# A four-layer convolution program on eight cores: the small map's projection, up-sampling and kernel sums move into the backward scan, and the up-sampling changes engine

**Profile.** The page is one execution under the profiler, slowest core; times in us unless marked ns, Lnnn a source line. Parts: engine busy times, 40 slices in busy tenths (PEclk is TensorE's granted clock), DMA queues, the critical chain, the costliest instruction groups (busy, mean ns, idle before and its releaser), DMA issues. The chain is left out here.

```text
span 1499.0 us, 26524 instructions; the slowest of 8 cores (1473.4 to 1499.0 us)
## 1 busy us (share of the span) xinstructions
PE 1300.1 (87%) x11048; PEld 1123.9 (75%) x11048; DVE 910.1 (61%) x1364; ACT 435.9 (29%) x839; POOL 520.7 (35%) x455
## 2 busy tenths in 40 slices
PE   1987978999979999999999999599767898888886
PEld 1444767888878888889988888255467888788885
DVE  6765868879741010102322323965579999999997
ACT  2144756657542000001000000100034544445431
POOL 3154757641006000001000000855246656666641
PEclk9988989889879999999999999789889999999998
DMA  8499667779540000000000000000000000000000
GB/s 259 103 169 208 127 119 141 138 128 160 106 161 3 1 1 1 1 1 1 1 1 1 1 1 1 0 0 1 1 1 1 1 1 6 1 1 1 6 1 7
DMA packets 69346, 69.82 MB, mean 47 GB/s; under 512 B 21280, under 2 KB 64752, under 8 KB 68585
## 3 DMA queue, kind: packets, MB, share of 16 engines
q1 hardware_dynamic: 53369, 57.49, 18.3%
q0 software_dynamic: 4208, 5.87, 2.5%
q10 hardware_dynamic: 11648, 4.74, 1.5%
HBM read 59.85 MB, written 12.50 MB: 48 GB/s over the span
## 5 line engine op out<-in xcount | busy, mean ns | idle before, releaser
L1233 PE MATMUL ps<-pad,w1T 128*128 128x96 f32 x3420 | 432.0, 281 | 21.8 <-DVE pad L1570 0.2
L1233 PEld LDWEIGHTS ps<-pad,w1T 128*128 128x128 f32 x3420 | 401.7, 194 | 50.7 <-DVE pad L1570 50.5
L1570 DVE SCALAR_TENSOR_TENSOR pad<-ps,pad 128x96 f32<-128x96 f32 x190 | 48.9, 257 | 385.7 <-PE ps L1233 385.7
L1351 PE MATMUL ps<-Fwin,pad 128*128 128x176 f32 x1296 | 231.8, 326 | 43.2 <-DVE wcmT L1770 18.3
L1351 PEld LDWEIGHTS ps<-Fwin,pad 128*128 128x128 f32 x1296 | 200.7, 196 | 61.1 <-DVE wcmT L1770 22.8
L761 POOL TENSOR_TENSOR pad<-pad 128x768 f32<-128x768 f32 x108 | 160.4, 1485 | 134.8 <-PE ps L1336 114.3
L677 POOL TENSOR_TENSOR work<-pad 128x392 f32<-128x392 f32 (+1 forms) x52 | 72.3, 1422 | 241.3 <-DVE pad L1436 241.3
L1030 ACT ACTIVATE pad<-ps 128x384 f32<-128x384 f32 x216 | 94.5, 488 | 130.5 <-PE ps L1336 130.1
L1336 PE MATMUL ps<-cst,pad 128*128 128x128 f32 x693 | 100.1, 281 | 15.2 <-DVE pad L1748 7.9
L1506 DVE TENSOR_REDUCE pad<-ps 128x8 f32<-128x968 f32 x72 | 83.9, 1166 | 39.7 <-PE ps L1149 39.5
L793 ACT ACTIVATE tiny<-tiny 128x1 f32<-128x1 f32 x4 | 0.8, 203 | 361.8 <-DVE tiny L1427 361.8
(11 more groups left out here) (234 smaller groups left out, 1941.5 us busy)
## 6 DMA issues: line engine op xcount, KB each, us to landing
pad<-qparts SPq DMA_DIRECT2D x72, 192.0 KB, 7.3
pad<-values SPq DMA_DIRECT2D x144, 64.3 KB
qparts<-work SPq DMA_DIRECT2D x12, 576.0 KB, 3.9
XG<-in_x SPq DMA_DIRECT2D x4, 1152.0 KB, 11.8
XG<-in_x SPq DMA_DIRECT2D x12, 384.0 KB, 10.4
work<-in_L_conv_feat_s SPq DMA_DIRECT2D x1, 4096.0 KB
work<-kparts SPq DMA_DIRECT2D x36, 108.0 KB, 5.3
pad<-in_qmask POOLq DMA_DIRECT2D x12, 264.0 KB, 5.9
```

Source lines behind the costliest of these rows:

```text
L1233: m = mm(ps[:, bank, 0:W], w1T[:, t, :], rows[:, src, t:t + W], start=False, stop=(t == 8))
L1351: i = mm(ps[:, 3 * (c % 2) + j // 2, 256 * (j % 2):256 * (j % 2) + WINS * CPG], PTS[(2 * c + j // 3) % 4][0:WK, 128 * (j % 3):128 * (j % 3 ...
```

**Starting point.**

| | us |
|---|---|
| median of 3 runs | 1512.23 |
| the three runs | 1510.58, 1512.23, 1551.8 |
| span of the profiled execution, slowest core (core 6) | 1499.0 |
| spans of the eight cores in it | 1473.4 to 1499.0 |
| TensorE busy | 1300.1 (87%) |
| VectorE busy | 910.1 (61%) |
| GpSimd busy | 520.7 (35%) |
| ScalarE busy | 435.9 (29%) |

**Computes.**

```python
x = x + attention(_gn(x), ...)                 # layer 0
x = x + message_pass(_gn(x), ...)              # layer 1
x = x + conv3x3(_gn(x), weight) + bias         # layer 2
x = x + deformable(_gn(x), feat_s, ...)        # layer 3

# layer 1: a scan over the 96 rows, down and then up; each step needs the row before it
def step(carry, old_slice):
    new = relu(conv9(carry, conv_w) * scale + shift) + old_slice
    return (new, new)

# layer 3: the small map feat_s (a 32 x 32 map, after its resizing over batch and channels)
feat_up = jax.image.resize(feat_s, (B, feat_s.shape[1], H, W), method='bilinear')
atten = sigmoid(gap @ w_atten.T)
feat_arm = einsum('bchw,oc->bohw', feat_l * (1.0 + atten), w_fsm)
off_feat = einsum('bchw,oc->bohw', concat([feat_arm, feat_up * 2.0]), w_off)
om = conv3x3(off_feat, w_cm) + b_cm            # offsets and masks of 8 groups x 9 taps
out = deform_conv(feat_up, off_y, off_x, mask, w_dcn, b_dcn)
return relu(out) + feat_arm
```

**Modification.** The projection of the small map (four matrix instructions of 512 columns, in two halves) moves from behind the scan into two messages of its backward half, each ahead of that message's wait for its row. ScalarE takes the two halves out of the accumulators during the scan, and the halving of the offset kernels' sums moves there too. GpSimd does the offset kernels' sums and the whole up-sampling before it waits for the normalised map. Where VectorE had one fused multiply-and-add for each third, GpSimd has a multiplication and an addition. TensorE no longer waits for the projection's copy ahead of layer 2; VectorE waits for the end of the up-sampling ahead of its memset of Y's border.

```diff
@@ GpSimd @@
             kernel_sums([...], w2T).then_inc(S["u2_sums"], 1)
+            g.wait_ge(S["wt_ev"], len(JOBS) + 1)
+            g.wait_ge(S["y_ps"], 2)
+            kernel_sums(w3U, wcmT).then_inc(S["u3_sums"], 1)
+
+            def upsample(src, diff, dst, end):
+
+                nc.gpsimd.tensor_tensor(diff, src(1, FH), src(0, FH - 1), ALU.subtract)
+                nc.gpsimd.tensor_copy(dst(1, end, 3), src(0, FH))
+                nc.gpsimd.tensor_copy(dst(0, 1, 1), src(0, 1))
+                nc.gpsimd.tensor_copy(dst(end - 1, end, 1), src(FH - 1, FH))
+                g.drain()
+                for k in (1, 2):
+                    nc.gpsimd.tensor_scalar(dst(1 + k, end - 1, 3), diff, k / 3.0, None, ALU.mult)
+                g.drain()
+                for k in (1, 2):
+                    i = nc.gpsimd.tensor_tensor(dst(1 + k, end - 1, 3), dst(1 + k, end - 1, 3), src(0, FH - 1),
+                                                ALU.add)
+                return i
+            g.wait_ge(S["y_ev"], 1)
+            upsample(lambda a, b: ys[:, a:b, :], yd[:, 0:FH - 1, :],
+                     lambda a, b, n: yr[:, a:b:n, :], H)
+            g.drain()
+            upsample(lambda a, b: yr[:, :, a:b], cd[:, :, 0:FH - 1],
+                     lambda a, b, n: Y[:, :, a:b:n], W).then_inc(S["y_up"], 1)
 
             g.wait_ge(S["gn_dve_apply"], 3)
...
-            g.wait_ge(S["wt_ev"], len(JOBS) + 1)
-            g.wait_ge(S["y_ps"], 1)
-            kernel_sums(w3U, wcmT).then_inc(S["u3_sums"], 1)
@@ ScalarE @@
             transposed(range(EARLY + W2_JOBS, len(JOBS)))
-            gn_root(2)
-            gn_apply(2, padm[:, 1:H + 1, 1:W + 1])
-
-            act.wait_ge(S["y_ps"], 1)
             for hh in range(2):
+                act.wait_ge(S["y_ps"], hh + 1)
                 i = nc.scalar.activation(ys[...], ps[:, 5 + hh, :], ACT.Copy, scale=2.0)
             i.then_inc(S["y_ev"], 1)
-            gn_root(3)
-
-            act.wait_ge(S["att_ps"], 1)
-            nc.scalar.activation(att, ps[:, 7, 0:1], ACT.Sigmoid).then_inc(S["att_sg"], 1)
             for u in (Fmap[:, 0:864], wextra[:]):
                 act.wait_ge(S["u3_sums"], 1)
                 i = nc.scalar.activation(u, u, ACT.Copy, scale=0.5)
             i.then_inc(S["u3_ready"], 1)
+            gn_root(2)
+            gn_apply(2, padm[:, 1:H + 1, 1:W + 1])
+            gn_root(3)
+
+            act.wait_ge(S["att_ps"], 1)
+            nc.scalar.activation(att, ps[:, 7, 0:1], ACT.Sigmoid).then_inc(S["att_sg"], 1)
@@ TensorE @@
-            def message(k, bank, src, job=None):
+            def message(k, bank, src, job=None, part=None):
                 mm(ps[:, bank, 0:W], shiftd[:], ones[:], start=True, stop=False)
...
+                if part is not None:
+                    project_map(part)
                 pe.wait_ge(S["row_new"], k)
...
+            def project_map(part):
+                if part == 0:
+                    pe.wait_ge(S["wt_ev"], len(JOBS) + 1)
+                m = mm(ps[:, 5 + part, :], sqT[:, 4, :], Fmap[:, 512 * part:512 * part + 512], start=True, stop=True)
+                m.then_inc(S["y_ps"], 1)
...
             for pair in range(LATE_STEPS // 2, (H - 2) // 2):
                 i = pair * 2 + 1
-                message(i + (H - 1), 0, bass.ds(i * -1 + (H - 1), 1))
-                message(i + H, 1, bass.ds(i * -1 + (H - 2), 1))
+                part = 0 if pair == LATE_STEPS // 2 + 1 else None
+                message(i + (H - 1), 0, bass.ds(i * -1 + (H - 1), 1), part=part)
+                part = 1 if pair == LATE_STEPS // 2 + 1 else None
+                message(i + H, 1, bass.ds(i * -1 + (H - 2), 1), part=part)
             gn_mean(2)
-            pe.wait_ge(S["wt_ev"], len(JOBS) + 1)
-            for hh in range(2):
-                m = mm(ps[:, 5 + hh, :], sqT[:, 4, :], Fmap[:, 512 * hh:512 * hh + 512], start=True, stop=True)
-            m.then_inc(S["y_ps"], 1)
 
             pe.wait_ge(S["u2_ready"], 1)
             pe.wait_ge(S["y_ev"], 1)
@@ VectorE @@
             third = 1.0 / 3.0
-            def upsample(src, diff, dst):
-                V.tensor_tensor(diff[:, 0:FH - 1], src[:, 1:FH], src[:, 0:FH - 1], ALU.subtract)
-                V.tensor_copy(dst[:, 1:3 * FH:3], src)
-                V.tensor_copy(dst[:, 0:1], src[:, 0:1])
-                V.tensor_copy(dst[:, 3 * FH - 1:3 * FH], src[:, FH - 1:FH])
-                v.drain()
-                for k in (1, 2):
-                    V.scalar_tensor_tensor(out=dst[:, 1 + k:3 * FH - 1:3], in0=diff[:, 0:FH - 1],
-                                           scalar=k * third, in1=src[:, 0:FH - 1], op0=ALU.mult, op1=ALU.add)
-                v.drain()
-            v.wait_ge(S["y_ev"], 1)
-            upsample(ys, yd, yr)
-            upsample(yr.rearrange("p a b -> p b a"), cd.rearrange("p a b -> p b a"),
-                     Y.rearrange("p a b -> p b a"))
...
+            v.wait_ge(S["y_up"], 1)
             V.memset(YG[:, 0:W], 0.0)
```

More of the change, by code:

```diff
@@ L313, in build_program @@
         row_ps row_new
-        u2_sums u2_ready r2_ready c2_ps c2_x gap_in att_ps att_sg gn_scale y_ps y_ev u3_sums u3_ready r3_ready xg_ready arm_ps arm_added arm_kept
+        u2_sums u2_ready r2_ready c2_ps c2_x gap_in att_ps att_sg gn_scale y_ps y_ev y_up u3_sums u3_ready r3_ready xg_ready arm_ps arm_added arm_kept
         om_ps om_act om_ev omt_ps omt_xy om_sig om_abs coord
```

**Effect.** Run time went up by 1.2%.

| | before | after |
|---|---|---|
| median, us (20 runs each) | 1512.49 | 1530.9 |
| ratio, 95% interval | 1 | 1.012 (1.0091 to 1.0149) |
| span of the profiled execution, slowest core | 1499.0 | 1528.8 |
| spans of the eight cores | 1473.4 to 1499.0 | 1496.2 to 1528.8 |

The kernel became slower by 1.2%, about 18 us. The forecast of 1497.5 us (1490 to 1506) missed.

A forecast was written before the change was run, and what follows sets the result against it. The prediction took the scan's message chain, then layer 2 on TensorE, to bound the kernel. It summed 1512.2 - 18 (layer 2) + 3 (projection in the scan) to 1497.5 us, range 1490 to 1506.

The forecast's parts named there:

- GpSimd's sums in the scan before left messages at 2.6 us: Scan: GpSimd's earlier sums left messages at 2.6 us, of which the eighteen passes take 2.25 us.
- the gain in layer 2: Layer 2: it ends near 1040.9 us instead of 1059, 18 us gained, with one restart of about 2.5 to 4 us remaining.
- The other side named in the forecast: Scan: GpSimd's long strided operations hold memory access VectorE's message addition needs, stretching some 75 steps by 0.25 us, to 1516 us.
- the forecast's share from the gaps: Start of layer 2: with up-sampling gone from VectorE, GpSimd's combinations take about 0.9 us each; gaps and second slow restart go.
- the 2 us of the earlier start: Layer 2's start: TensorE need not wait for the projection's copy, so it starts some 2 us earlier, near 944.5 us.
- The projection in the scan: Scan: four projection instructions of about 0.85 us each, against 0.3 us of slack per message on TensorE, add about 3 us.
- GpSimd's own time: Scan: up-sampling some 24,000 elements at about 1.8 ns takes 40 to 60 us, ending long before the scan's remaining 190 us.

**Why the prediction was wrong.**

The forecast was 1497.5 us, faster than the 1512 us before. The measured time is 1530.9 us, 1.2% slower. Its layer 2 came out, its backward scan did not.

**The cause.** In the backward scan VectorE does three short things per row: it adds the message to the next row (one operand in PSUM, one in SBUF; TensorE waits for it), adds the finished row to x (both operands in SBUF; nobody waits for it), and takes statistics. While GpSimd ran the up-sampling in instructions of up to 9.3 us, the addition to x did not run until GpSimd was done: on core 0 it took 4.36, 3.61 and 13.30 us instead of 0.26, and in the instances beside GpSimd's additions, its subtraction and its copy it ended 0.02 to 0.12 us behind them. Beside GpSimd's multiplications of 9.3 us it ended 7.3 us into them. The next message's addition stood behind it in VectorE's order, and TensorE behind that, once for 9.30 us. The backward scan went from 244.6 to 273.1 us on the median core. Two runs show that it is this: with the second operand of the addition to x read from PSUM and nothing else changed, the scan took 245.7 us beside the same GpSimd work, and the kernel 0.986 of the time before (that kernel adds other data to x, so only its time counts); with GpSimd's up-sampling cut into instructions of under 1 us, on the same elements, the scan again took 245.7 us and the kernel 1493.5 us, 0.987 of the time before.

The Trainium skill, page "SBUF — State Buffer", section "Who interferes with whom", says that a VectorE instruction with two SBUF inputs contends with a GpSimd instruction that reads SBUF, as its second input comes through a read interface that the two engines share, and that one with at most one SBUF input outside the two-port modes does not. The trace agrees in both halves: 13.30 us for the addition with two SBUF operands, 0.24 to 0.26 us for the one that has a PSUM operand.

**The step that failed: "GpSimd's sums in the scan before left messages at 2.6 us", so GpSimd's work in the scan is free.** The rows were right and the inference was not. Those sums were nine instructions of about 0.45 us each, within 4.2 us, in which only one or two of VectorE's additions to x fell, and VectorE is idle for 1.66 us in each message, so a wait for one of them would have been hidden. The up-sampling's long instructions take 2.3 to 9.3 us. The sign was in the same trace of before, on the other side: beside VectorE's up-sampling, whose instructions have two SBUF operands too, GpSimd's eight combinations took 33.42 us where four take 3.67 us when undisturbed. The forecast used this for the gain in layer 2 and did not turn it round for the scan. That VectorE's up-sampling is what slowed them is borne out by the kernel with the up-sampling back on VectorE: the eight took 33.66 us there, and 9.65 us in the changed kernel.

**The other side named in the forecast.** It named memory access held by GpSimd, with 0.25 us on each of 75 messages, ending at 1516 us, as a way that it did not expect. The kind of mechanism was right, the instruction and the size were not: not the addition that TensorE waits for but the one that nobody waits for, and not a little on each message but seven additions of 1.58 us and more, within 48 us. In all, 12 additions of core 0 took 36.7 us together.

**What the forecast had no term for: TensorE's clock in the scan.** On core 0, after TensorE had stood waiting for 2.48 us and 1.72 us (until 748.8 and 753.0 us), its granted clock fell from 1.00 to 0.50, the lower of its two levels (1.2 instead of 2.4 GHz). It was back at 1.00 from 765 to 771 us, and fell again until 809 us, 22 us beyond the last wait. At 0.50 a message takes 4.5 us instead of 2.6. Of core 0's 33.3 us (277.9 - 244.6), the ten messages beside the long instructions (738.05 to 786.93 us) make 48.9 - 26.0 = 22.9 us, waits and half clock together; the five messages behind them, which wait for nothing but run at half clock, make 22.4 - 13.0 = 9.4 us; the projection's messages make most of the rest. The half clock within the backward scan lasted 24 to 55 us on the eight cores: the two cores with 24 us have the shortest scan (270.4 us), the three with 48 to 55 us the longest (277.8 and 277.9). No core had any there in the kernels with the PSUM operand, with the short instructions and with the up-sampling back on VectorE, so it came with the waits.

**The gain in layer 2.** Forecast: 18 us, of it some 2 us by an earlier start. Measured from the first product to the last: 111.0 to 94.7 us, a gain of 16.3 us. The start did not come earlier against the end of the scan (10.8 and 10.6 us), as TensorE waited there for GpSimd's first combination and not for the projection's copy. So the forecast's share from the gaps, about 16 us, held, and the 2 us of the earlier start did not come. With the up-sampling in short instructions, and the scan undisturbed by it, the kernel took 1493.5 us, 0.987 of the time before, close to the 0.990 that was forecast.

**The projection in the scan.** Forecast: about 3 us (the sum as written, 1512.2 - 18 + 3, gives 1497.2; its 1497.5 goes with 3.4 us, four times 0.85, and a gain of 18.1); measured: 1.1 us with the copies and sums, read in the kernel that had the up-sampling back on VectorE. The 0.85 us per instruction had been taken from the stretch behind the scan, where the granted clock was 0.68; in the scan, at 1.00, the two instructions of one half take 1.05 us together, and 0.3 us of TensorE's wait cover a part of it.

**GpSimd's own time.** Forecast: 40 to 60 us, from 1.8 ns for an element, for which it names no row; measured: 57.6 us (728.99 to 786.57 us on core 0), 2.4 ns for each of some 24,000 elements. This step held.

**What stays open.** The median core's stages add up to +12 us, the measured difference is +18 us. In the one profiled execution of the changed kernel, cores 4 and 5 had a granted clock of 0.81 from 980 us on, through layer 2 and into layer 3, and are its slowest: layer 2 took 113.2 and 113.8 us there instead of about 94.7, the stage behind it 5.4 and 5.7 us more. A line of core 4's windows in layer 2:

```profile
1000.00:1020.00 20.00, 20.00 (x52) 11.34 (x51) 8.40 (x16) 0.00 (x0) 7.63 (x10) 0.81 0.00 0
```

The other six cores ran the same layer at 1.00, and so did all cores of the kernels with the operand in PSUM and with short instructions, in one profiled execution each. How often this comes was not measured. The kernel's time is that of its slowest core, and the recorded spans say that the change drove the cores apart: in the 15 executions after that the ratio uses, the slowest core was on average 18.3 us above the median core (1524.8 and 1506.5 us), in 12 executions of the kernel before, taken beside the experiments, 12.8 us (1511.6 and 1498.8). That is about the missing 6 us. Whether the spread of the half-clock stretches in the scan or the 0.81 on some cores makes it was not settled.

**What to carry to other kernels.**

Before work moves to GpSimd beside a latency-bound chain, list every VectorE instruction in that stretch with two SBUF operands, also those that nobody waits for, and compare the longest GpSimd instruction (and a pair without a gap) with VectorE's idle time per step (here up to 9.3 us against 1.66 us). If it is longer, cut the GpSimd work into pieces shorter than the idle time: it took 78 us instead of 58 here and turned a loss of 1.2% into a gain of 1.3%. Evidence that "GpSimd did not disturb this stage before" holds only for instructions of the length that it had then.

**What the runs showed of the hardware that was not expected.**

- VectorE's addition did not always get in between two GpSimd instructions that followed each other directly. On core 0 it started at 773.38 us, the first GpSimd addition ended at 779.18, the second ran from 779.13 to 786.57, and VectorE's ended at 786.68; all eight cores show such a wait across this pair, of 12.04 to 13.41 us. Beside the shorter pair of additions it did get in: started at 738.40, it ended at 740.67, 0.12 us behind the first (740.55), though the second had started at 740.51. The same holds between the subtraction and the copy. What decides between the two was not tested.
- Beside GpSimd's `tensor_scalar` of 2976 elements, VectorE's addition ended ahead of GpSimd's instruction. The instruction ran from 753.08 to 762.34 us and the addition ended at 760.38, 7.30 us into it; with the second it was 7.28 us of 9.26. The next addition, started at 760.96, ran in 0.26 us while GpSimd's was still recorded as running. Over all eight cores the release came 7.24 to 7.31 us into these instructions.
- TensorE's clock stayed at half for a while after the chain ran evenly again. On core 0 the last long addition ended at 786.68 us, and the granted clock was 0.50 until 809 us.
